# LayerNorm 1 through centred weights and a spread scale, the residual in channel order, and one matmul for rows and gate logits

## The edit

The input is read twice: in token order (xt), for the statistics only, and in channel order (x0T). LayerNorm 1 becomes a product: the mean over the channels is taken out of the weights of the first 1x1 convolution once (wcv1_c), and the scale of each pixel is spread over the partitions by a transpose of a broadcast column (spread), which VectorE multiplies with x0T. The residual is added to z in channel order, and one matmul of each tile of 128 pixels with a matrix of 136 columns (identity beside centred gate weights) gives the rows and the gate logits, which one ScalarE copy takes out of PSUM. The logits are scaled by LayerNorm 2's factor when they are ranked. LayerNorm 2's statistics are finished once for each routed part and no longer once a group, all its applications are on ScalarE, and the first 1x1 convolution has two PSUM accumulators in every step. The order of the steps on the engines is rearranged; when() gives the step and place of each routing part, and the last two pairs are routed in 2 and 4 parts where they had 5 each. The fields of a row are moved (META, then normalised row, then x1). All in all:

```diff
-XP = 4
+XP = 3
 
 TR = 512
 NJ = TR // 128
 REGION = T + TR
 NT = (T - EF) // TR + EF
-META = 2 * C
-ROWW = META + 4
+META = 4
+XN = META
+X1 = META + C
+ROWW = X1 + C
+FW = C + EF
+FS = 176
...
+            def load_xc(i, g):
+                sp.dma_start(x0T[:, i % XP, g, :], xc[:, i, g * GT:(g + 1) * GT]).then_inc(xc_in[i % XP][g], 16)
+
+            def load_xt(i):
+                sp.dma_start(xt[:, i % 2, :], x[:, i, :]).then_inc(xt_in[i % 2], 16)
...
-            def to_channels(src, sm):
-
+            def spread(i, u, g):
+
+                if i == 0:
+                    pe.wait_ge(nb0_ok, min(g, 1) + 1)
+                else:
+                    pe.wait_ge(nb1_ok, i)
+                wait(pe, xn_ok, i * NG + g)
                 for t in range(TG):
-                    last = pe.transpose(psT[:, t * 128:(t + 1) * 128], src(t), ident[:, :])
-                last.then_inc(sm, 1)
-
-            def t_x1(i, g):
-                pe.wait_ge(xn1_ok, i * NG + g + 1)
-                wait(pe, x1T_sb, i * NG + g)
-                to_channels(lambda t: xn1[:, (i + g) % 2, t * 128:(t + 1) * 128], x1T_ok)
-
-            def cv1(i, u, g, im, bank=0, banks=1):
+                    k = g * TG + t
+                    last = pe.transpose(psT[:, t * 128:(t + 1) * 128], rs1[:, u, 1, k:k + 1].to_broadcast([128, 128]),
+                                        ident[:, :])
+                last.then_inc(bc_ok, 1)
+
+            def cv1(i, u, g, im):
 
                 c = 2 * g + im
-                pe.wait_ge(x1T_sb, i * NG + g + 1)
-                wait(pe, y_ok, i * NC + c + 1 - banks)
-                mm(psM[:, bank, 0:CT], wcv1_s[:, im * 128:(im + 1) * 128], xn1T[:, (u + g) % 2, im * CT:(im + 1) * CT],
-                   True, True).then_inc(cv1_ok, 1)
+                pe.wait_ge(xn_ok, i * NG + g + 1)
+                wait(pe, y_ok, i * NC + c - 1)
+                mm(psM[:, 0, 0:CT] if im == 0 else psG[:, 0:CT], wcv1_c[:, im * 128:(im + 1) * 128],
+                   xnT[:, (u + g) % 2, im * CT:(im + 1) * CT], True, True).then_inc(cv1_ok, 1)
...
-            def t_z(i, g):
-                pe.wait_ge(z_ok, i * NC + 2 * g + 2)
-                wait(pe, x2T_sb, i * NG + g)
-                to_channels(lambda t: z[:, t * 128:(t + 1) * 128], zT_ok)
-
-            def t_x2(i, u, g):
-                pe.wait_ge(xr_act, i * NG + g + 1)
-                pe.wait_ge(xr_dve, i * NG + g + 1)
-                to_channels(lambda t: xr[:, u, g * TG + t, 0:C], x2T_ok)
-
-            def gate(i, g):
-                for p, (first, _) in enumerate(parts(i)):
-                    if first == g:
-                        wait(pe, gt_step, (routed(i, p) - 1) * GT_STEPS + 1)
-                pe.wait_ge(x2T_sb, i * NG + g + 1)
+            def rows_and_logits(i, g):
+                pe.wait_ge(x1_ok, i * NG + g + 1)
                 for t in range(TG):
-                    last = mm(logits[:, g * TG + t, :], xn2T[:, t * 128:(t + 1) * 128], wg_s[:, :], True, True)
-                last.then_inc(glog_ok, 1)
+                    last = mm(psT[:, t * FS:t * FS + FW], z[:, t * 128:(t + 1) * 128], wf[:, :], True, True)
+                last.then_inc(zT_ok, 1)
...
             def step(i, u, g):
                 i1, u1, g1 = ahead(i, u, g, -1)
-                i2, _, g2 = ahead(i, u, g, -2)
                 ia, ua, ga = ahead(i, u, g, LEAD)
-                ib, _, gb = ahead(i, u, g, LEAD + 1)
+                ib, ub, gb = ahead(i, u, g, LEAD + 1)
                 if is_pair(i):
                     conv(i, u, g, 0)
-                if is_pair(i2):
-                    gate(i2, g2)
                 if is_pair(i1):
-                    t_z(i1, g1)
+                    pe.wait_ge(xn_ok, min(i * NG + g + LEAD + 1, NP * NG))
+                    wait(pe, x1_sb, i1 * NG + g1)
+                    rows_and_logits(i1, g1)
                 if is_pair(i):
                     conv(i, u, g, 1)
                     conv(i, u, g, 2)
                 if is_pair(ib):
-                    if is_pair(i1):
-                        pe.wait_ge(x1_ok, i1 * NG + g1 + 1)
-                    t_x1(ib, gb)
+                    wait(pe, x1_sb, i * NG + g)
+                    spread(ib, ub, gb)
+                if g == 3 and is_pair(i + 1):
+                    router(i + 1)
+                if is_pair(i):
+                    cv2(i, u, g, 0)
                 for im in range(2):
-                    if is_pair(i):
-                        cv2(i, u, g, im)
                     if is_pair(ia):
                         cv1(ia, ua, ga, im)
-                if due(i, u, g, 3):
-                    rank(*due(i, u, g, 3))
-                if g == 3 and is_pair(i + 1):
-                    router(i + 1)
-                if is_pair(i1):
-                    if is_pair(ib):
-                        pe.wait_ge(x1T_sb, ib * NG + gb + 1)
-                    else:
-                        pe.wait_ge(x1_ok, i1 * NG + g1 + 1)
-                    t_x2(i1, u1, g1)
+                if is_pair(i):
+                    cv2(i, u, g, 1)
+                for part in due("rank", i, u, g):
+                    rank(*part)
...
+            def x1_rows(i, u, g):
+                act.wait_ge(zT_ok, i * NG + g + 1)
+                wait(act, scat[u][g], 16 * TG * (i // 2))
+                act.activation(xr[:, u, g * TG:(g + 1) * TG, X1:X1 + FW],
+                               psT[:, 0:TG * FS].rearrange("p (t c) -> p t c", c=FS)[:, :, 0:FW], ACT.Copy
+                               ).then_inc(x1_sb, 1)
 
             def norm2(i, u, g):
-                act.wait_ge(nb2_ok, i * NG + g + 1)
-                for t in range(TA):
-                    k = g * TG + t
-                    ins = act.activation(xr[:, u, k, 0:C], xr[:, u, k, C:2 * C], ACT.Identity,
+                for p, (a, b) in enumerate(parts(i)):
+                    if a <= g < b:
+                        act.wait_ge(nb2_ok, routed(i, p) + 1)
+                act.wait_ge(x1_sb, i * NG + g + 1)
+                for t in range(g * TG, (g + 1) * TG):
+                    ins = act.activation(xr[:, u, t, XN:XN + C], xr[:, u, t, X1:X1 + C], ACT.Identity,
                                          scale=rs2[:, 1, t:t + 1], bias=rs2[:, 3, t:t + 1])
                 ins.then_inc(xr_act, 1)
 
-            def x2T(i, g):
-                act.wait_ge(x2T_ok, i * NG + g + 1)
-                act.activation(xn2T[:, :], psT[:, 0:GT], ACT.Copy).then_inc(x2T_sb, 1)
-
...
             def step(i, u, g):
                 i1, u1, g1 = ahead(i, u, g, -1)
                 ia, ua, ga = ahead(i, u, g, LEAD)
-                ib, ub, gb = ahead(i, u, g, LEAD + 1)
-                ic, uc, gc = ahead(i, u, g, LEAD + 2)
-                if is_pair(ic):
-                    norm1(ic, uc, gc)
-                if due(i, u, g, 3):
-                    g_tanh(*due(i, u, g, 3))
+                if g == 4 and is_pair(i + 1):
+                    r_tanh(i + 1)
+                for part in due("number", i, u, g):
+                    g_tanh(*part)
+                for group in norms(i, u, g):
+                    norm2(*group)
+                if is_pair(i1):
+                    x1_rows(i1, u1, g1)
                 if is_pair(i):
                     s_act(i, u, g, 0)
                     s_act(i, u, g, 1)
-                if is_pair(ib):
-                    x1T(ib, ub, gb)
-                if is_pair(i):
                     z_act(i, g, 0)
-                if is_pair(i1):
-                    norm2(i1, u1, g1)
-                if is_pair(ia):
-                    y_act(ia, ua, 2 * ga)
+                for im in range(2):
+                    if is_pair(ia):
+                        y_act(ia, ua, 2 * ga + im)
                 if is_pair(i):
                     z_act(i, g, 1)
-                if is_pair(ia):
-                    y_act(ia, ua, 2 * ga + 1)
-                if g == 3 and is_pair(i + 1):
-                    r_tanh(i + 1)
-                if is_pair(i1):
-                    x2T(i1, g1)
...
+            def normed(i, u, g):
+
+                dve.wait_ge(bc_ok, i * NG + g + 1)
+                dve.wait_ge(xc_in[i % XP][g], 16 * (i // XP + 1))
+                wait(dve, cv1_ok, 2 * (i * NG + g - 1))
+                dve.tensor_tensor(xnT[:, (u + g) % 2, :], psT[:, 0:GT], x0T[:, i % XP, g, :], ALU.mult
+                                  ).then_inc(xn_ok, 1)
+
             def residual(i, u, g):
-                dve.wait_ge(zT_ok, i * NG + g + 1)
-                wait(dve, scat[u][g], 16 * TG * (i // 2))
-                dve.tensor_tensor(xr[:, u, g * TG:(g + 1) * TG, C:2 * C],
-                                  psT[:, 0:GT].rearrange("p (t c) -> p t c", c=C),
-                                  x_tile(i, g * TG, TG).rearrange("p (t c) -> p t c", c=C), ALU.add).then_inc(x1_ok, 1)
-
-            def stats2(i, u, g):
-
-                dve.wait_ge(x1_ok, i * NG + g + 1)
-                n = Count((i * NG + g) * LN_STEPS)
-                for t in range(TG):
```

(245 more changed lines are left out.)

84 lines of the change are left out of this document (30 added, 54 removed).

## The program it belongs to

```python
x = x + conv_block(_ln_c(x))                  # LayerNorm 1 over the channels, eps 1e-6
t = tokens(x)                                 # 25600 rows of 128
t = t + ffn_block(_ln_t(t))                   # LayerNorm 2, eps 1e-5

def conv_block(x):
    a, m = split(silu(W_cv1 x + b_cv1))       # 1x1, 128 -> 64 + 64
    gate = top-2 of 4 of softmax(mean(m) W_r + b_r), for each image
    moe = sum over the 2 chosen e of gate_e * silu(conv3x3(m, W_exp[e]) + b_exp[e])
    return silu(W_cv2 [a, m, moe] + b_cv2)    # 1x1, 192 -> 128

def ffn_block(t):
    top_w, top_i = top_k(t @ Wg + bg, 2); top_w = softmax(top_w)
    return sum over the 2 chosen e of top_w_e * (gelu(t @ W1[e] + b1[e]) @ W2[e] + b2[e])
```

## Where the time went without the edit

| | before |
|---|---|
| time, median of 3 runs | 1435.08 us (1433.37 to 1439.69) |
| the profiled execution's own time | 1443.35 us |
| its span in the profile | 1441.5 us |
| TensorE busy | 1278.0 us, 89% |
| VectorE busy | 1001.6 us, 69% |
| ScalarE busy | 830.4 us, 58% |
| GpSimd busy | 758.6 us, 53% |
| DMA, mean rate | 164 GB/s |

### Profiler output for the unedited kernel

One profiled execution on the slowest core, in us unless ns is written; L12 is line 12 of the kernel. 1 busy time (PEld: TensorE's weight loads), 2 busy tenths in 40 slices (PEclk: granted clock), 3 DMA queues, 4 the chain that ended last, 5 costly groups with the idle time before them and its releaser, 6 DMA issues. The chain is left out here.

```text
span 1441.5 us, 24991 instructions
## 1 busy us (share of the span) xinstructions
PE 1278.0 (89%) x6822; PEld 963.8 (67%) x6822; DVE 1001.6 (69%) x3123; ACT 830.4 (58%) x1536; POOL 758.6 (53%) x873
## 2 busy tenths in 40 slices
PE   4699889999999988717999999999679999999995
PEld 2466656666666655416788888888568888888884
DVE  7557776767766567755677777777547777777774
ACT  4455455555464423305677677777457777777673
POOL 3402546442433344442567667777716666766666
PEclk9799999999999989958999999999889999999998
DMA  8402243322212121167579786758347675656550
GB/s 289 127 12 87 98 150 114 116 81 82 77 42 69 49 80 57 57 221 298 200 235 321 260 293 231 265 169 275 103 172 243 208 257 188 231 180 237 170 189 12
DMA packets 84873, 235.83 MB, mean 164 GB/s; under 512 B 37060, under 2 KB 37332, under 8 KB 76080
## 3 DMA queue, kind: packets, MB, share of 16 engines
q1 hardware_dynamic: 53104, 155.77, 32.6%
q0 software_dynamic: 31680, 79.01, 15.0%
HBM read 202.92 MB, written 89.91 MB: 203 GB/s over the span
## 5 line engine op out<-in xcount | busy, mean ns | idle before, releaser
L821 ACT ACTIVATE h<-psM,wset 128x512 f32<-128x512 f32 x456 | 300.8, 686 | 207.7 <-PE psM L504 207.6
L504 PE MATMUL psM<-xh,wset 128*128 128x512 f32 x912 | 373.1, 410 | 4.0 <-DVE xl L1157 4.0
L1169 DVE TENSOR_TENSOR hl<-h,hh 128x1024 fp32r<-128x1024 f32 x228 | 279.5, 1226 | 118.4 <-ACT hh L827 114.4
L462 POOL DMA_INDIRECT first_rows<-xr,idx x200 | 194.4, 972 | 309.6 <-DVEq L1043 254.2
L483 POOL DMA_INDIRECT second_rows<-xg x228 | 243.4, 1068 | 79.9 <-issue 79.7
L487 POOL DMA_INDIRECT out<-xg x228 | 237.5, 1042 | 82.1 <-issue 82.1
L504 PE MATMUL psM<-yp,wcur 64*128 64x320 f32 x1440 | 229.2, 462 | 9.3 <-DMA wcur<-wexp 9.3
L504 PEld LDWEIGHTS psM<-xh,wset 128*128 128x128 f32 x912 | 174.0, 191 | 41.7 <-DVE xl L1157 5.7
L504 PEld LDWEIGHTS psM<-yp,wcur 64*128 64x128 f32 x1440 | 140.5, 197 | 72.2 <-issue 33.0
L504 PE MATMUL psT<-hh,wset 128*128 128x512 f32 x456 | 185.7, 408 | 1.0 <-DVE hl L1169 1.0
L504 PE MATMUL psG<-hh,wset 128*128 128x512 f32 x456 | 184.7, 405 | 1.1 <-DVE hl L1169 1.1
(11 more groups left out here) (144 smaller groups left out, 1983.6 us busy)
## 6 DMA issues: line engine op xcount, KB each, us to landing
wset<-w_split SPq DMA_DIRECT2D x114, 1026.5 KB
xg<-first_rows SPq DMA_DIRECT2D x57, 520.0 KB, 4.6
xg<-second_rows SPq DMA_DIRECT2D x57, 520.0 KB, 3.6
X<-x SPq DMA_DIRECT2D x21, 320.0 KB, 4.2
X<-x SPq DMA_DIRECT2D x3, 1600.0 KB, 13.9
first_rows<-blank SPq DMA_DIRECT2D x9, 520.0 KB, 4.5
second_rows<-blank SPq DMA_DIRECT2D x9, 520.0 KB, 4.1
wcur<-wexp SPq DMA_DIRECT2D x32, 144.0 KB, 2.9
```

The source lines that it names most:

```text
L462: pool.indirect_dma_start(rows[0], bass.IndirectOffsetOnAxis(ap=idx[:, u, t:t + 1], axis=0), xr[:, u, t, :], None).then_inc(scat[u][g], 16)
L504: return pe.matmul(o, l, r, start=start, stop=stop)
L821: act.activation(h[:, c, :], psM[:, c, :], ACT.Gelu, bias=bias(t, c)).then_inc(h_ok, 1)
L1169: dve.tensor_tensor(hl[:, t.two, a:a + 2, :], h[:, a:a + 2, :], hh[:, t.two, a:a + 2, :].bitcast(F32), ALU.subtract).then_inc(hl_ok, 1)
```

## Forecast, written ahead of the run

The prediction took TensorE to set the pace of the convolution and routing stage. From 1435 us it took 40 for work and 30 for waits and added 20 for new waits: 1385 us, between 1357 and 1415.

## On the chip

The edit saved 5.3% of the run time.

| | before | after |
|---|---|---|
| time, median of 4 runs | 1435.61 us (1433.37 to 1439.69) | 1359.64 us (1359.33 to 1361.61) |
| ratio of after to before, 95% interval | | 0.947 (0.9441 to 0.9498) |
| the profiled execution's own time | 1443.35 us | 1359.56 us |
| its span | 1441.5 us | 1357.8 us |
| TensorE busy | 1278.0 us, 89% | 1206.9 us, 89% |

The kernel is 76 us faster by the medians. That execution also had a lower granted clock of TensorE, 0.951 over its span, than fourteen others of the same kernel, measured beside the experiments: 0.957 to 0.963, at 1429.1 to 1437.0 us. The four of the changed kernel had 0.956 to 0.959.

The account below looks back on a forecast made before the run.

Parts of the forecast that it names:

- TensorE's work sets the step: Convolution and routing stage: TensorE, busy 46.91 of 50 us, sets the pace; 1.0 us less work a step, 40 us in all.
- 136 columns between 8 and 320 in price: Added matmuls of rows and logits: by columns about 0.44 us each, 2.2 for five; 1.7 a step taken as an estimate.
- the forecast's own lower case: Five added matmuls of 136 columns: 1.3 us a step if loading the weights hides most of the stream.
- Waits that go, 30 us at most: First stage: TensorE's waits for the one accumulator (17.0 us) and the gate matmuls' copied operand (8.9) go, about 30 at most.
- New waits take back 20 us: First stage: the new order's waits, for VectorE's residual and the shared PSUM tile, take back some 20 us.
- The other wait forecast: Shared PSUM tile: the spread scale's product must leave it first, with VectorE's routing chain queued; part of the 20 us.
- the feared case: VectorE's long chains hold the residual, TensorE stands over 1.5 us more each step: about 1450 us; chance of slower 0.07.
- The second stage unchanged: Second stage: same transfers and work as before, so no term for it in the sum.

## Looking back

### Why the prediction was right, and where its sizes were off

The main cause of the 76 us is that TensorE, which sets the pace of the first stage, has less to do and to wait for in each of 40 steps: the profile has 545.0 us for them before and 459.2 after. Of these 85.8 us, about 45 are removed work, about 12 the clock, and the remaining 29 waits. But the profiled execution of before was 8 us over its median, at a granted clock of 0.951 where fourteen others of that kernel had 0.957 to 0.963 and the changed kernel has 0.956 to 0.959. So most of the 12 us of clock probably belong to that one execution (no trace of another shows its steps), and the 76 us of the medians are about 45 of work and 29 of waits, with a few of clock and 2 lost outside the steps.

- **TensorE's work sets the step: right.** The forecast took away 2.73 us a step (transposes of z and of the second normalised rows, gate matmuls), added an estimated 1.7 for five matmuls of 136 columns, and made 40 us of it. From start to start the pieces measured 2.49 and 1.36, so 1.13 a step, 45 us. That this work is on the path was tested: the same five matmuls done a second time cost 1.16 us a step and made the changed kernel 41.7 us slower (1401.3 us).
- **136 columns between 8 and 320 in price: too dear.** The forecast set a matmul of 136 columns at 0.44 us by interpolation between those of 8 and 320 columns, and took 0.34, the middle of its range. Five of them, done a second time, cost 0.23 each, just what five matmuls of 8 columns cost in the kernel before (1.14 us). The price did not grow from 8 to 136 columns, which fits the forecast's own lower case, that loading the tile of z as weights hides the stream; no run tests that reason by itself. The identity beside the gate weights was free: with rows and logits by their own transposes and matmuls a plain step was 0.4 us longer and the kernel took 1379.0 us, 19.4 more.
- **Waits that go, 30 us at most: too small, and one cause of two.** Waits of TensorE for ScalarE fell from 41.9 to 7.4 us in sight, and each wait costs 0.16 us of overlap besides. The forecast named the single accumulator of the first 1x1 convolution. A plain step of before had two gaps between 1x1 convolutions, of 0.33 and 0.50 us. With the single accumulator and the old alternation of these convolutions put back, the changed kernel took 1364.9 us, 5.2 more, and only the smaller gap came back. For the larger one three tiles of LayerNorm 2 have to stand on ScalarE as well, 1.25 us in the queue between z and the 1x1 convolution's output; with those given to VectorE and the single accumulator kept, the kernel before took 1415.9 us, 16 less than the unchanged one measured beside it, and the larger gap was closed. The prediction did not read ScalarE's order. A second accumulator with LayerNorm 2 left in that queue was not run, nor was the copy for the gate matmuls (8.9 us of waits) taken away by itself.
- **New waits take back 20 us: half of the mechanism right, the size too large.** TensorE waits 12.9 us for VectorE's residual and 3.7 for the ranking's counts, together 16.6 against 2.7 before, so 14 more. They fall on the steps in which VectorE has a ranking chain ahead of the residual; a plain step has none. The other wait forecast, for the product with the spread scale to leave the shared PSUM tile, ended no wait in the steps, and the feared case, over 1.5 us in every step, did not come. Old and new waits together were put at 10 us of gain and came to about 29: this is the term that was most off.
- **The clock: a term that was missing.** In the steps TensorE had the lower of its two levels (1.2 and 2.4 GHz) for 37.6 us before and 13.4 after. Work takes up to twice as long there (five transposes of z 1.23 us where they take 0.67), so at most half the difference, 12 us, is gained in this pair of executions, and by the clocks above most of it is not in the medians. In before the clock fell for 3.4 us about once a pair, behind a stretch in which TensorE waited 1.25 us and was busy 8.04 of 9.80 us:

```profile
310.00:319.80 9.80, 8.04 (x47) 5.30 (x44) 6.56 (x39) 6.33 (x17) 5.29 (x7) 1.00 0.23 82
319.80:323.20 3.40, 3.40 (x15) 2.51 (x16) 2.96 (x13) 0.93 (x3) 0.00 (x0) 0.50 0.55 123
```

  The Trainium skill, "TensorE: Matmul & The Clock Gate", Part 1, says that the slow level is the default and that activity on the array lifts it. The trace agrees: in the kernel before the granted clock was 0.50 from 44.0 to 53.4 us, with TensorE busy for 0.12 of these 9.4 us, and it was 1.00 from 57 us on, with the convolutions under way. The same page, Part 4, says that a transpose does not count as work in the same way as a matmul. The kernel with the one matmul taken apart agrees in direction: with the transposes of z back, its clock fell behind three of five waits of 1.1 us for the residual, TensorE busy for 8.7 of 9.8 us around each, and the changed kernel's fell behind none of five. That run also brought back the narrow matmuls, so which of the two it was stays open.
- **The start and the end: missing as well.** The first convolution begins 10.6 us later. VectorE now has the products of the first groups in its queue, ahead of the statistics of pair 1, and waits for TensorE's mean of the weights; its sums for the router begin at 48.24 us and no longer at 37.63. TensorE stood for VectorE's statistics twice, first those of pair 0, then those of pair 1:

```profile
24.01 1.33 PE L561 MATMUL psT<-ident,rs 128*128 128x128 f32 x5 [5.96 <-DVE rs L893]
...
43.02 1.33 PE L561 MATMUL psT<-ident,rs 128*128 128x128 f32 x5 [7.96 <-DVE rs L893]
```

  With the statistics of pair 0 moved ahead of that mean the first convolution began at 59.9 us and no longer at 64.1. The end of the stage, on the other hand, became 7.6 us shorter (51.0 to 43.4). That was not tested; the logits of the last group no longer wait for normalised rows, their transpose and its copy, and the last pair is routed in 4 parts and no longer in 5.
- **The second stage unchanged: right**, 760.6 and 759.6 us between its first and last transposes. The second read of the input did no harm in the steps, where the DMA share rose from 0.24 to 0.34.

The range held the time, 2.6 us from its lower end. The expected gain of 50 us was short of the 76 because the work was set 5 us and the waits some 19 us too small. The clock was not in the sum, and gave little of the 76; the loss at the start was not in it either, and was nearly covered by the end of the stage.

### What to carry to other kernels

On an engine that is busy over 90% of a stage, read the gain from one plain step, from the start of each piece to the start of the next, because busy times overlap and short waits cost more than the idle time in sight. Look also at what stands in the other engine's queue between two results that this engine waits for. Where a float32 tile has to be loaded as weights for a narrow matmul anyway, further columns, such as the 128 of an identity that does a transpose, cost nothing here. And before a profiled execution is divided up, set its time and granted clock beside those of other executions: most of the 12 us of clock in the ledger here were probably that execution's own.

### What the runs showed of the hardware

- Five float32 matmuls of 136 columns, each with its own 128 x 128 weights, behind five others cost 1.16 us, and five of 8 columns 1.14; one of 320 columns 0.54. At 136 columns the price was that of 8.
- Waits of 0.17 and 0.34 us in sight stretched the distance between matmuls by 0.33 and 0.50 us: each also lost the 0.16 us by which two records otherwise overlap (0.70 us long, 0.54 apart).
- With equal busy time (8.7 of 9.8 us) the granted clock fell to 0.50 behind three of five waits of 1.1 us where transposes and matmuls of 8 columns followed, and behind none of five where matmuls of 136 columns did.
- Executions of the kernel before differed in the granted clock of the whole span, 0.951 to 0.963, and in time with it, 1443.4 to 1429.1 us.
